# Banded blur matrices laid out in DRAM, and the order of the first two tiles rewritten on all engines

### What does this kernel compute?

```python
def tok(x, taps):                       # taps: 3
    x = max_pool(x, 2, stride=1)        # SAME: y[t] = max(x[t], x[t+1])
    x = depthwise_conv(x, taps)         # blur over three frames, SAME
    return max_pool(x, 2, stride=2)     # 128 frames are left

def attn(h):                            # causal, one head of 64
    Q, K, V = h @ Wq + bq, h @ Wk + bk, h @ Wv + bv
    return softmax(causal(Q @ K.T / 8)) @ V

def ffn(h):                             # 8 experts, the best 2 weighted
    xn = layernorm(h) * gamma + beta
    w = softmax over the top 2 of (xn @ Wr + br), 0 elsewhere
    return sum(w[e] * (gelu(xn @ W1[e] + b1[e]) @ W2[e] + b2[e]) for e in range(8))

h = tok(x, taps)
h = h + attn(layernorm(h))
h = h + ffn(layernorm(h))
```

### What does the change do?

The three blur matrices come as an input `band`, laid out by the host, and are loaded by one DMA behind the first group of x; the instructions that made them are gone. The second group of x is issued without a wait, and `attn_sb` is issued ahead of `rows_sb`. On TensorE the first two blurs stand ahead of the weight folds that they stood behind, three warming products are gone, the last `blur_odd` stands behind `turn_x2(1)`, and the first two `down` of tile 0 stand behind `up(1, 1)`. ScalarE takes x1 and u of tile 0 ahead of w1. VectorE does both maxima and the first moments ahead of the folds, takes the low part of w1 behind the smallest values of tile 0, and does `scale_2(0)` ahead of `smallest(1)`. GpSimd's `fold_b1` stands ahead of `turn_spread_2(0)`, behind the scores of tile 0.

```diff
-def audio_tower(nc, x, rows, attn, w1, w1_cols, w2, out, w_dram):
+def audio_tower(nc, x, band, rows, attn, w1, w1_cols, w2, out, w_dram):
...
-        above = sb("above", [P, P])
-        below = sb("below", [P, P])
...
-        blur_part = sb("blur_part", [P, 2, P])
...
+        band_in = sem("band_in")
...
-        blur_part_ready = sem("blur_part_ready")
-        blur_ready = sem("blur_ready")
...
                 sp.dma_start(x_sb[:, :, lo:hi].rearrange("t r b c -> t r (b c)"), three).then_inc(x_in[g], 16)
 
             load_group(0)
-
-            sp.wait_ge(rows_in, 16)
+            sp.dma_start(blur[:], band).then_inc(band_in, 16)
             load_group(1)
+
             sp.wait_ge(attn_in, 16)
             load_group(2)
             sp.dma_start(w1_sb[:], w1).then_inc(w1_in, 16)
...
         def _(pool):
             nc.gpsimd.memset(minus_half[:], -0.5).then_inc(zeroed, 1)
             nc.gpsimd.memset(one[:], 1.0).then_inc(zeroed, 1)
-            for m in (ident, above, below, mask):
+            for m in (ident, mask):
                 nc.gpsimd.memset(m[:], 0.0).then_inc(zeroed, 1)
-            pool.wait_ge(zeroed, 6)
-            for m, base in ((ident, 0), (above, 1), (below, -1)):
-                nc.gpsimd.affine_select(out=m[:], in_=m[:], compare_op=ALU.not_equal, fill=1.0, base=base,
-                                        pattern=[[-1, P]], channel_multiplier=1).then_inc(consts, 1)
+            pool.wait_ge(zeroed, 4)
+            nc.gpsimd.affine_select(out=ident[:], in_=ident[:], compare_op=ALU.not_equal, fill=1.0, base=0,
+                                    pattern=[[-1, P]], channel_multiplier=1).then_inc(consts, 1)
             nc.gpsimd.affine_select(out=mask[:], in_=mask[:], compare_op=ALU.is_ge, fill=MASKED, base=0,
                                     pattern=[[-1, T]], channel_multiplier=1).then_inc(consts, 1)
 
...
 
             turn_spread_1(0)
             turn_spread_1(1)
+
+            pool.wait_ge(scores_done, 1)
+            fold_b1()
             turn_spread_2(0)
-            fold_b1()
 
             def add_first(d):
                 pool.wait_ge(yw_ready, PAIRS * d + 2)
...
 
         @block.scalar
         def _(act):
+            act.dma_start(attn_sb[:], attn).then_inc(attn_in, 16)
             act.dma_start(rows_sb[:], rows.unsqueeze(0).to_broadcast([P, 3 + 2 * C + E])).then_inc(rows_in, 16)
-            act.dma_start(attn_sb[:], attn).then_inc(attn_in, 16)
-            act.wait_ge(zeroed, 6)
+            act.wait_ge(zeroed, 4)
             nc.scalar.activation(exp_warm[:], minus_half[:, 0:1], ACT.Exp)
 
             def copy_even(g):
...
             nc.scalar.activation(beta_row[:], beta_sb.to_broadcast([C, P]), ACT.Copy).then_inc(row_ready, 1)
             copy_even(0)
             copy_even(1)
+            take_x1(0)
+            take_u(0)
             take_w1(0)
             take_w1(1)
-            take_x1(0)
-            take_u(0)
             scale_1(1)
             exps(0)
             take_probs(0)
...
             def smallest(p):
                 dve.wait_ge(scores_done, p + 1)
                 if p == 0:
-                    dve.wait_ge(consts, 4)
+                    dve.wait_ge(consts, 2)
                 else:
                     dve.wait_ge(probs_ready, J * p)
                 for j in range(J):
...
             dve.wait_ge(fold_ready, 1)
             V.tensor_scalar(centre[:].rearrange("p (s c) -> p s c", s=2), fold[:].unsqueeze(1).to_broadcast([P, 2, C]), -1.0 / C,
                             None, ALU.add).then_inc(centre_ready, 1)
-            dve.wait_ge(rows_in, 16)
-            V.tensor_scalar(blur_part[:, 0], ident[:], taps_sb[:, 2:3], None, ALU.mult)
-            V.tensor_scalar(blur_part[:, 1], ident[:], taps_sb[:, 0:1], None, ALU.mult).then_inc(blur_part_ready, 1)
-            V.tensor_scalar(blur[:, 1], ident[:], taps_sb[:, 1:2], None, ALU.mult)
-            dve.wait_ge(blur_part_ready, 1)
-            dve.wait_ge(consts, 3)
-            V.scalar_tensor_tensor(out=blur[:, 0], in0=above[:], scalar=taps_sb[:, 0:1], in1=blur_part[:, 0],
-                                   op0=ALU.mult, op1=ALU.add)
-            V.scalar_tensor_tensor(out=blur[:, 2], in0=below[:], scalar=taps_sb[:, 2:3], in1=blur_part[:, 1],
-                                   op0=ALU.mult, op1=ALU.add).then_inc(blur_ready, 1)
             pool_pairs(0)
             dve.wait_ge(attn_in, 16)
             V.tensor_scalar(bqk_c[:], bqk_sb, 1.0 / C, None, ALU.mult).then_inc(bqk_ready, 1)
+            dve.wait_ge(centre_ready, 1)
             V.tensor_scalar(centre_g[:], centre[:], gamma_sb, None, ALU.mult).then_inc(centre_ready, 1)
+            pool_pairs(1)
+            pool_z(0)
+            moments_1(0)
+            variance_1(0)
             dve.wait_ge(attn_w_centred, 1)
             dve.wait_ge(bqk_ready, 1)
             V.tensor_scalar(wqk_t[:, 0:2].rearrange("p s c -> p (s c)"), mixed[0:C, 0:2 * C], bqk_c[:, 0:1], -SCALE, ALU.add, ALU.mult)
             V.tensor_scalar(wqk_t[:, 2], mixed[0:C, 2 * C:3 * C], bqk_c[:, 1:2], None, ALU.add).then_inc(wqk_t_ready, 1)
+            dve.wait_ge(rows_in, 16)
             for half in (slice(0, C), slice(C, P)):
                 last = V.scalar_tensor_tensor(out=wuv[half, 1, half], in0=bv_sb[half], scalar=1.0 / C,
                                               in1=mixed[half, 3 * C:4 * C], op0=ALU.mult, op1=ALU.add)
             last.then_inc(attn_w_ready, 1)
-            pool_pairs(1)
-            pool_z(0)
-            moments_1(0)
-            variance_1(0)
-            dve.wait_ge(folds_done, 1)
-            for half in (slice(0, C), slice(C, P)):
-                last = V.tensor_copy(wuv[half, 0, half], mixed[half, 4 * C:5 * C])
-            last.then_inc(attn_w_ready, 1)
             pool_z(1)
-            V.tensor_copy(wr_hl[:, 0], mixed[:, 5 * C + E:5 * C + 2 * E]).then_inc(wr_hi_ready, 1)
-            V.tensor_tensor(br_f[:], mixed[:, 5 * C:5 * C + E], br_sb, ALU.add).then_inc(bias_ready, 1)
-            dve.wait_ge(wr_hi_ready, 1)
-            V.tensor_tensor(wr_hl[:, 1], mixed[:, 5 * C + E:5 * C + 2 * E], wr_hl[:, 0].bitcast(F32), ALU.subtract).then_inc(wr_ready, 1)
             dve.wait_ge(rstd1_ready, 1)
             for j in range(J):
                 last = V.tensor_scalar(xh1[0][:, j % 2, j // 2], h_all[:, j], mom1[:, j, 0:1], rstd1[0][:, j:j + 1],
                                        ALU.subtract, ALU.mult)
             last.then_inc(xh1_ready, 1)
+            dve.wait_ge(folds_done, 1)
+            for half in (slice(0, C), slice(C, P)):
+                last = V.tensor_copy(wuv[half, 0, half], mixed[half, 4 * C:5 * C])
+            last.then_inc(attn_w_ready, 1)
+            V.tensor_copy(wr_hl[:, 0], mixed[:, 5 * C + E:5 * C + 2 * E]).then_inc(wr_hi_ready, 1)
+            V.tensor_tensor(br_f[:], mixed[:, 5 * C:5 * C + E], br_sb, ALU.add).then_inc(bias_ready, 1)
+            dve.wait_ge(wr_hi_ready, 1)
+            V.tensor_tensor(wr_hl[:, 1], mixed[:, 5 * C + E:5 * C + 2 * E], wr_hl[:, 0].bitcast(F32), ALU.subtract).then_inc(wr_ready, 1)
             moments_1(1)
             variance_1(1)
 
...
                                 w1_hi[:, 4 * half:4 * half + 4].rearrange("p e h -> p (e h)").bitcast(F32),
                                 ALU.subtract).then_inc(ffn_w_ready, 1)
 
-            take_w1_rest(0)
+            pool_pairs(2)
             take_v(0)
             shift_1(1)
-            pool_pairs(2)
             smallest(0)
+            take_w1_rest(0)
             take_w1_rest(1)
             take_even(2)
             pool_pairs(3)
...
             residual(0)
             moments_2(0)
             pool_z(2)
+            scale_2(0)
             smallest(1)
-            scale_2(0)
             moments_1(2)
             variance_1(2)
             take_even(3)
...
                 lo, hi = GROUPS[g]
                 width = (hi - lo) * C
                 if g == 0:
-                    pe.wait_ge(blur_ready, 1)
+                    pe.wait_ge(band_in, 16)
                 pe.wait_ge(y_ready, g + 1)
                 if g >= 2:
                     pe.wait_ge(z_even_ready, g)
...
 
             def step(k):
                 p, t, r, d, o = k, k - 1, k - 2, k - 3, k - 4
-                down(d, 0)
-                down(d, 1)
+
+                if d > 0:
+                    down(d, 0)
+                    down(d, 1)
                 logits(r)
                 up(r, 0)
                 turn_x1(p)
                 up(r, 1)
+                if d == 0:
+                    down(d, 0)
+                    down(d, 1)
                 turn_probs(t)
                 project(p)
                 if live(o):
...
 
             pe.wait_ge(warm_ready, 1)
             keep_warm(12)
-            pe.wait_ge(consts, 4)
+            blur_even(0)
+            blur_odd(0)
+            pe.wait_ge(consts, 1)
             pe.wait_ge(attn_in, 16)
             pe.wait_ge(centre_ready, 1)
```

(16 more changed lines are left out.)

### What did one profiled run look like?

How to read it: one execution, slowest core, us unless ns; L and a number is a source line. 1 busy time by engine, 2 the same in 40 slices (tenths; PEclk the granted TensorE clock), 3 DMA queues, 4 the chain that set the end, 5 groups by cost and what they waited for, 6 DMA issues and landing times.

```text
span 142.4 us, 2584 instructions
## 1 busy us (share of the span) xinstructions
PE 128.9 (91%) x669; PEld 75.6 (53%) x669; DVE 108.7 (76%) x546; ACT 95.7 (67%) x185; POOL 48.7 (34%) x54
## 2 busy tenths in 40 slices
PE   6898899597999799989998999899899899998993
PEld 2374536374655654664586458545663454552452
DVE  3479699899984597788969887985688778579271
ACT  4012672369769988998899798889964978662400
POOL 5002200621121127603940582156006822705570
PEclk9999999999999999999999999999999999999998
DMA  3499800000066000850193029105739100671912
GB/s 73 115 274 370 325 0 0 5 0 0 5 151 148 5 0 5 201 131 2 14 229 97 0 78 220 40 12 120 177 85 224 27 2 9 163 168 63 248 30 74
DMA packets 9022, 13.85 MB, mean 97 GB/s; under 512 B 944, under 2 KB 3376, under 8 KB 9008
## 3 DMA queue, kind: packets, MB, share of 16 engines
q1 hardware_dynamic: 8288, 12.92, 35.2%
q10 hardware_dynamic: 720, 0.77, 2.2%
HBM read 12.50 MB, written 1.18 MB: 96 GB/s over the span
## 4 chain that ended last, share of the span: by engine, by line
PE 65%; ACT 12%; DMA 9%; issue 5%; DVE 4%; ACTq 1%; POOL 1%; SPq 0%
PE expert L951 19%; PE hidden L937 13%; PE hidden L938 9%; ACT g_sb L477 5%; ACT L477 4%; DMA w_sb<-in_w 4%; DMA attn_sb<-in_attn 3%; PE turned L998 3%; PE scores L990 3%; PE mixed L1022 3%; PE turned L963 2%; PE expert L922 2%; PE mixed L1010 1%; PE expert L906 1%; PE expert L916 1%
## 5 line engine op out<-in xcount | busy, mean ns | idle before, releaser
L477 ACT ACTIVATE g_sb<-hidden,b_f 128x512 f32<-128x512 f32 x64 | 40.8, 683 | 13.8 <-PE hidden L938 11.0
L937 PE MATMUL hidden<-x2t,w_hi 128*128 128x512 f32 x64 | 29.6, 462 | 4.5 <-ACT g_sb L477 4.5
L951 PE MATMUL expert<-g_sb,w_b 128*64 128x512 f32 x120 | 29.7, 607 | 0.6 <-ACT g_sb L477 0.5
L938 PE MATMUL hidden<-x2t,w_lo 128*128 128x512 f32 x64 | 25.3, 396 | 0.0
L718 DVE SCALAR_TENSOR_TENSOR yw<-expert,w_b,w_bc 128x512 f32<-128x512 f32 x30 | 21.7, 740 | 3.5 <-DMA w_bc<-w_dram 2.5
L346 POOL TENSOR_TENSOR rstd<-ve,minus_half 128x4 f32<-128x4 f32 x8 | 8.1, 1009 | 45.0 <-DVE ve L657 45.0
L937 PEld LDWEIGHTS hidden<-x2t,w_hi 128*128 128x128 f32 x64 | 12.1, 189 | 13.8 <-issue 12.2
L342 POOL TENSOR_TENSOR rstd<-ve,minus_half 128x4 f32<-128x4 f32 x8 | 8.1, 1013 | 26.3 <-DVE ve L609 26.3
L362 POOL TENSOR_TENSOR y<-yw 128x512 f32<-128x512 f32 x8 | 10.3, 1284 | 13.9 <-DVE yw L718 7.3
L951 PEld LDWEIGHTS expert<-g_sb,w_b 128*64 128x64 f32 x120 | 7.1, 135 | 12.7 <-issue 7.6
L938 PEld LDWEIGHTS hidden<-x2t,w_lo 128*128 128x128 f32 x64 | 12.1, 190 | 1.0 <-issue 0.2
(11 more groups left out here) (152 smaller groups left out, 221.0 us busy)
## 6 DMA issues: line engine op xcount, KB each, us to landing
w_bc<-w_dram SPq DMA_DIRECT2D x30, 256.0 KB, 4.7
x_sb<-in_x SPq DMA_DIRECT2D x3, 768.0 KB, 7.7
out<-h_all SPq DMA_DIRECT2D x7, 128.0 KB, 2.0
x_sb<-in_x SPq DMA_DIRECT2D x2, 384.0 KB, 4.3
w_bc<-w_dram ACTq DMA_DIRECT2D x2, 256.0 KB, 5.6
w_cols_sb<-in_w_cols SPq DMA_DIRECT2D x1, 260.0 KB, 9.0
w_b<-in_w SPq DMA_DIRECT2D x1, 258.0 KB, 8.5
w_sb<-in_w SPq DMA_DIRECT2D x1, 256.0 KB, 6.1
```

What stands on the lines that cost most here:

```text
L477: nc.scalar.activation(g_sb[r % 2][e][:], hidden[e % 2][:], ACT.Gelu, bias=b1_f[:, e:e + 1]).then_inc(g_ready, 1)
L937: MM(hidden[e % 2][:], w1_hi[:, e], x2t[r % 2][:], start=True, stop=False)
L938: MM(hidden[e % 2][:], w1_lo[:, e], x2t[r % 2][:], start=False, stop=True).then_inc(hidden_done, 1)
L951: last = MM(pair_bank(d, q)[half * C:(half + 1) * C], w2_sb[:, 2 * q + half], g_sb[d % 2][2 * q + half][:], start=True, stop=True)
```

### What were the times without the change?

| | |
|---|---|
| median of 3 runs | 144.64 us (144.62 to 145.28) |
| the profiled execution | 144.32 us, span 142.4 us |
| TensorE (PE) | 128.9 us busy, 91% |
| VectorE (DVE) | 108.7 us, 76% |
| ScalarE (ACT) | 95.7 us, 67% |
| GpSimd (POOL) | 48.7 us, 34% |
| DMA | 13.85 MB, mean 97 GB/s |
| granted TensorE clock, mean | 0.995 |

### Faster or slower?

Change in run time: +0.57%.

| | before | changed |
|---|---|---|
| median, 19 runs each | 144.82 us (144.22 to 145.28) | 145.35 us (145.06 to 147.28) |
| ratio, 95% interval | | 1.0057 [1.0037, 1.0077] |
| the profiled execution | 144.32 us, span 142.4 us | 145.06 us, span 143.2 us |

The changed kernel is slower by 0.6%. Twelve of its executions took 145.06 to 145.47 us at a mean granted clock of 0.993 to 1.0, and seven took 146.56 to 147.28 us at 0.983 to 0.988; the ratio leaves out the three slowest of these (147.25, 147.25 and 147.28 us). Before, all nineteen lay at or under 145.28 us.

A forecast was written before the change was run, and what follows sets the result against it. VectorE was taken as the limit of the ramp, TensorE from 42 us on. Logits at 42.5 plus 4.1 us, less up to 0.3, against 46.62 gave 0 to 0.3 us won; forecast 0.5: 144.1 us, range 143.2 to 144.9.

The forecast's parts named there:

- the matrices, x and w1 come sooner: Ramp: building the blur matrices (5.43 to 6.54 us) goes, second x group leaves earlier, ScalarE's first copy no longer awaits w1.
- 1.1 us is won by the second tile's variance: Ramp, where VectorE was taken as the limit: an estimated 1.1 us won by the end of the second tile's variance.
- VectorE's shift for tile 3 comes some 1.5 us earlier: End of ramp: shift at 40.38 us comes some 1.5 us earlier, with x2t; logits start at 42.5, not 43.93 us.
- it is 4.1 us from the start of the logits to the end of the turn: First repeated step, TensorE: logits to turn 1.80 us, downs 1.87, the turn itself about 0.45; together 4.1 us.
- TensorE would idle for x2t: Ahead of the logits: TensorE idles for x2t, with the two downs (1.87 us) now ahead of the turned probabilities.
- the time gets worse if VectorE wins under 1.1 us: Strongest opposite case: w1, x or matrices land late, moved downs outweigh the ramp, about 145.4 us; slower by over 0.5%: 0.11.
- 0.5 us is won in all: Whole kernel: point forecast of 0.5 us won, giving 144.1 us; up to 1 us if VectorE wins more than counted.
- the forecast's own sum: End of the first turned probabilities: 42.5 + 4.1 = 46.6, less 0.3 if x2t comes sooner; 0 to 0.3 us won.

### Why the forecast of 144.1 us was wrong

The main cause of the slower time is the two downs (1.87 us of TensorE) moved behind the logits of the first repeated step. ScalarE has x2t of the second tile only at 42.9 us. Before, TensorE ran the downs while it waited; now it idles 1.64 us and runs them afterwards, in front of the turned probabilities on which the next table load and gelu hang. With the downs alone put back the turn ended at 46.34 instead of 47.29 us and the kernel took 144.21 us, ratio 0.9979 [0.9961, 0.9997] to the kernel before. With only the downs moved in the old kernel it took 146.34 us, ratio 1.0153 [1.0097, 1.0209].

The traces add up when each is counted from VectorE's shift for tile 3 to the end of the turned probabilities, which leaves out how early the ramp came. The kernel before took 6.24 us for this (40.38 to 46.62) and the changed one 7.63 (39.66 to 47.29); with only the downs moved in the old kernel it was 7.64 (40.69 to 48.33), and with the downs and the last blur both put back 6.24 again (40.11 to 46.35). So the moves on TensorE cost 1.39 us, the new ramp won 0.72, and the 0.67 us between them are the loss in the trace.

- That the matrices, x and w1 come sooner: right. The first maximum began at 5.21 instead of 6.54 us, the second at 7.22 instead of 9.10, the product with w1 at 11.29 instead of 12.61.
- That 1.1 us is won by the second tile's variance: it was 0.86 us (14.88 to 14.02).
- That VectorE's shift for tile 3 comes some 1.5 us earlier: this is the step that failed. It came 0.72 us earlier (40.38 to 39.66), and x2t of the second tile was done at 42.91 instead of 43.63 us, so that the logits began at 42.96 and not at 42.5. The landing of x does not explain it: in the four other traces with the changed order on VectorE the shift stood at 39.66 to 40.40 us and in the other trace of the old order at 40.69, and no pair of these is 1.5 us apart. VectorE had won 1.17 us by the shift for tile 2 (30.68 to 29.51), but from there on it and TensorE were fed by ScalarE. The new order puts the scaling of tile 0, which waits 0.52 us for GpSimd's rstd, ahead of the smallest values of tile 1; so ScalarE idled 3.80 us and started the exps of tile 1 at 27.04 instead of 26.72 us, later than before. Its copy of the first x2t stands behind them and came only 0.70 us earlier. The forecast followed VectorE's queue and did not ask which other engine the pair's order feeds. With that pair alone swapped back the exps started at 25.61 and the shift came at 38.90 us, 1.48 us ahead of the kernel before, though x had landed 0.28 us later in that run than in the changed kernel's. That this order on VectorE is what the ramp lacked is shown by the trace alone: the times of that kernel, 145.91 us and ratio 1.0002 [0.995, 1.0055], settle nothing, as four of its five executions had a lower clock.
- That it is 4.1 us from the start of the logits to the end of the turn, with the downs among it: right to 0.2 us. It was 4.33 us (42.96 to 47.29), the turn taking 0.60 and not 0.45. That TensorE would idle for x2t and that the two downs would then be paid for was foreseen.
- That the time gets worse if VectorE wins under 1.1 us: the case came in, but not by the causes named (late transfers); the cause was the order on VectorE. The threshold was higher than 1.1 us: the shift would have had to come 1.39 us earlier. With 4.33 us from logits to the end of the turn, the logits would have had to start at 42.29 to match the 46.62 us of before, and they started at 42.96.
- That 0.5 us is won in all: the forecast's own sum gave 0 to 0.3, and the 0.3 rested on x2t coming still sooner, which it did not. Nothing in the sum bears the rest.
- Not forecast at all: the idle time can bring down the clock. Seven of nineteen executions of the changed kernel had a lower mean clock and took at least 1.09 us more than any of the other twelve. The middle of the twelve, 145.2 us, is only 0.4 us above the 144.82 of before; the other 0.4 us in the ratio 1.0057 comes from the executions with the lower clock (146.56 to 146.99 us) that are in it. In the one traced execution with a lower clock, that of the kernel with the pair on VectorE swapped back, TensorE idled 1.64 us to 42.20 us, and its clock fell to 0.50 between 43 and 44 us and was back at full from 47 us on; eight products took 3.11 us there and 1.94 at full clock. With the idle time filled by products of zeros none of nine executions fell so, and the ratio was 1.0053 [1.0035, 1.0072]. That ratio is no lower, so what the clock costs on average is not settled to a few tenths of a us; that the schedule alone makes it slower is.

That the last blur moved is not the cause: with it alone put back the turn ended at 47.31 us as in the changed kernel. It is not free either: the first down needs the last second maximum behind that blur, and with the downs alone put back the stretch from shift to turn was 6.68 us (39.66 to 46.34), 0.44 more than with both put back. The new ramp is not the cause either: with the blur and the downs put back the kernel took 144.07 us, ratio 0.996 [0.9939, 0.998].

### What carries over to other kernels?

Work that is ready belongs ahead of the instruction that waits; moved behind it, all that the wait would have hidden of it is added: 1.40 us of 1.87 in the kernel before, and 0.95 in the changed one, where the late last blur would have held it up as well. When a pair of instructions on one engine is swapped, price the change at the engines each one feeds, not in the queue in which both stand. And let the point forecast be the sum that was written down.

### What did the runs show of the hardware?

In one trace TensorE's granted clock fell from 2.4 to 1.2 GHz behind an idle stretch of 1.64 us in a phase in which it was otherwise full: the stretch ended at 42.20 us, and the clock fell between 43 and 44 us. In the three other traces with such a stretch (1.62 to 1.64 us) the clock stayed at 1.00 behind it, so the fall does not come in every execution. The kernels with that idle time of 1.62 to 1.64 us had a mean clock of 0.988 or less in 14 of 32 executions (7 of 19 of the changed kernel, 2 of 4 with the last blur put back, 1 of 4 of the old kernel with the downs moved, 4 of 5 with the pair on VectorE swapped back); in the 62 executions with a recorded clock of kernels without it (37 of the kernel before, 10 and 6 with the downs put back, 9 with the idle time filled) it was 0.993 or more, also where 0.83 us of idle time was left. Only one of the 14 was traced, so that their clock fell at the same place is inferred. The Trainium skill, page "TensorE: Matmul & The Clock Gate", section "What's actually happening", says that a monitor sets the clock by how busy the engine has lately been; the one traced execution with the fall agrees, with 1.00 before the idle time and 0.50 behind it.

GpSimd's rstd of tile 1 took 1.91 us in the changed kernel, and 1.02 us for tile 0, as its timeline shows. Beside the longer one VectorE ran the maximum of two tiles of x from 13.93 to 15.15 us.

```profile
9.81 1.02 POOL L337 TENSOR_TENSOR rstd<-ve,minus_half 128x4 f32<-128x4 f32 x1 [7.89 <-DVE ve L606]
14.10 1.91 POOL L337 TENSOR_TENSOR rstd<-ve,minus_half 128x4 f32<-128x4 f32 x1 [3.27 <-DVE ve L606]
```

The Trainium skill, page "SBUF — State Buffer", section "SBUF: two separate sides", says that a VectorE instruction with two inputs in SBUF and a GpSimd instruction that reads SBUF take one pair of ports in turns, each for its whole length; the row agrees within what it can tell, as it is 0.89 us longer than the one of tile 0 and the maximum was done 1.05 us after it began. In the kernel before, where that maximum came later, rstd of tile 1 took 1.01 us. It cost nothing on VectorE's way: the shift behind it waited 0.57 us, but the smallest values after it waited for the scores anyway (16.38 us). What it cost ScalarE, whose scaling of tile 1 waits for the same shift, was not measured.

The landing of x differs between executions of nearly the same front: the first maximum began at 5.21, 5.22, 5.46, 5.49 and 5.63 us, the second at 7.12 to 8.39, and the whole ramp moved with them by up to 0.74 us (the shift for tile 3 at 39.66 to 40.40). Two single traces are not to be compared at their ends to less than that; compare events from a common start.
